# A four-layer graph network on one core: table fills in small pieces from SyncE, half of one fill a stage later, one norm computed again, new timetables

### Which function is being tuned?

```python
N, E = 100000, 25000                     # nodes (rows of 128 floats), edges; dst is sorted, src isn't
edge_index = stack([src, dst])
h = relu(layernorm(x)); x = x + L0(h)    # weighted sums into src rows of h[dst], plus a scaled h
h = relu(layernorm(x)); x = x + L1(h)    # two SAGE layers: relu(mean of h[src] over dst @ W_l.T + b + h @ W_r.T)
h = relu(layernorm(x)); x = x + L2(h)    # per-edge MLP of h[src], h[dst], edge_attr; mean over dst; update MLP, layernorm
h = relu(layernorm(x)); x = x + L3(h)    # relu(h @ W_self.T + b + mean of h[dst] over src @ W_n.T + b_n)
```

### What does the change do?

- Fills: each chunk's fill becomes 2 to 8 DMAs of 256 KB, issued by SyncE, each after a step of the chunk's stream (`FILL`), where it was one DMA of 1 or 2 MB from ScalarE.
- `sums`: sage1 and sage2 now fill columns 0 to 127 (26 MB each) and mlp fills columns 128 to 255 (52 MB). The contiguous run of each write becomes 512 bytes, where it was 2 KB.
- `h2s`, the normed source rows that mlp stored and final loaded (13 MB each way), is gone: final loads the rows themselves and norms them again (`s_` steps on VectorE and ScalarE).
- `TIMES` is new for all six stages. Periods, before and after: gcn 8877, 8991; sage1 6708, 6484; sage2 6746, 6286; mlp 9000, 8994; mean 6895, 6594; final 7700, 7700.

```diff
-def fill_rows(eng, table, a, b, row, filled, c):
-    to = table[:, a:b].rearrange("(c p z) f -> c p z f", p=P, z=ZR)[c]
-    eng.dma_start(to, row.unsqueeze(1).to_broadcast([P, ZR, b - a])).then_inc(filled, 16)
-def fill_half(eng, table, k, half, filled, c):
-    w = ZR * D
-    to = table.rearrange("(c p z) f -> c p (z f)", p=P, z=ZR)[c][:, half * w:(half + 1) * w]
-    eng.dma_start(to.rearrange("p (n f) -> p n f", f=CH),
-                  k.zero[:, :].unsqueeze(1).to_broadcast([P, w // CH, CH])).then_inc(filled, 16)
+def fill_rows(eng, table, a, b, row, filled, c, z=0, rows=ZR):
+    to = table[:, a:b].rearrange("(c p z) f -> c p z f", p=P, z=ZR)[c][:, z:z + rows, :]
+    eng.dma_start(to, row.unsqueeze(1).to_broadcast([P, rows, b - a])).then_inc(filled, 16)
+def fill_nodes(steps):
+    return [Node(f"fill{q}", SYNC, 100, after=((step, 0, 0),), main=False) for q, step in enumerate(steps)]
...
 # gcn
+        FILL = ("weigh", "x_mean_var", "x_norm", "y", "lead", "match", "combine", "keep")
-                if name == "fill":                      # ScalarE
-                    fill_rows(act, tb.node, W1, WT, k.b12[:, :], e.filled, i * G + c)
+                if name.startswith("fill"):             # SyncE
+                    q = int(name[4:])
+                    sp.wait_ge(e.done[c], at.after(i, FILL[q]))
+                    fill_rows(sp, tb.node, W1, WT, k.b12[:, :], e.filled, i * G + c, 2 * q, 2)
...
 # sage1: FILL = ("x1", "combine"); sage2: FILL = ("mix", "combine")
-                    fill_half(act, tb.sums, k, 0, e.filled, i * G + c)
+                    fill_rows(sp, tb.sums, 0, D, k.zero[:, 0:D], e.filled, i * G + c, 4 * q, 4)
...
-                    fill_half(act, tb.sums, k, 1, e.filled, i * G + c)
+                    fill_rows(sp, tb.sums, 0, D, k.zero[:, 0:D], e.filled, i * G + c, 8 + 4 * q, 4)
...
 # mlp: FILL = ("x2s", "x1d", "x2d", "msg")
+                    fill_rows(sp, tb.sums, D, 2 * D, k.zero[:, 0:D], e.filled, i * G + c, 4 * q, 4)
-                if name == "put_h2s":
-                    sp.wait_ge(e.done[c], at.after(i, "s_norm"))
-                    put(kept_h2s, tb.h2s, gs, i, c)
...
 # final
+                 + ln("s_", after=(("get_side", 1, 0),))
-                sp.dma_start(flat(h2[c][:, :, :]), chunk_rows(tb.h2s, i, c)).then_inc(e.side_in[c], 16)
+                norm_vector(nc, dve, e.done[c], at, i, "s_", name, e.b[c], x2[c])
+                norm_scalar(nc, act, e.done[c], at, i, "s_", name, e.b[c], k.eps[:, :], h2[c], x2[c], ACT.Relu)
```

More of the change, by code:

```diff
@@ L48 @@
 TIMES = {
-    "gcn": (8877, (
[28 rows of a table removed]
-    )),
[22 rows of a table removed]
-    )),
[22 rows of a table removed]
-    )),
-    "mlp": (9000, (
[26 rows of a table removed]
-    )),
-    "mean": (6895, (
[24 rows of a table removed]
+    "gcn": (8991, (
[28 rows of a table added]
+    )),
[23 rows of a table added]
+    )),
[23 rows of a table added]
+    )),
+    "mlp": (8994, (
[30 rows of a table added]
+    )),
+    "mean": (6594, (
[24 rows of a table added]
     )),
     "final": (7700, (
[13 rows of a table removed]
[15 rows of a table added]
     )),
@@ L437, in __init__ @@
         self.x2s = edge_rows("x2_src")
-        self.h2s = edge_rows("h2_src")
         self.x2d = edge_rows("x2_dst")
@@ L456, in __init__ @@
         self.b12 = sb("b12", [P, 2 * D], F32)
-        self.zero = sb("zero_row", [P, CH], F32)
+        self.zero = sb("zero_row", [P, W1], F32)
         self.ones = sb("ones", [P, P], BF16)
@@ L1073, in gcn_phase @@
                  + fetch_nodes(4, "y")
-                 + [Node("lead", VECTOR, 2100, after=(("get_keys", 1, 0), ("add1", 1, 0))), Node("dup", VECTOR, 160), Node("leader", VECTOR, 160),
-                    Node("fill", SCALAR, 450, after=(("leader", 0, 0),), main=False)]
-                 + edge_tail(False, None, bank="edge")
+                 + [Node("lead", VECTOR, 2100, after=(("get_keys", 1, 0), ("add1", 1, 0))), Node("dup", VECTOR, 160), Node("leader", VECTOR, 160)]
+                 + edge_tail(False, None, bank="edge") + fill_nodes(FILL)
                  + [Node("get_keys", SYNC, 450, after=(("match", 0, 0),), main=False)])
@@ L1118, in _ @@
                 sp.wait_ge(e.kept[c], RD * 16 + 1)
+            sp.wait_ge(e.filled, NCH * len(FILL) * 16)
             for d in range(len(dn.slots)):
@@ L1184, in step @@
                 norm_scalar(nc, act, e.done[c], at, i, "x_", name, e.b[c], k.eps[:, :], h[c], x[c], ACT.Relu)
-                if name == "fill":
-                    fill_rows(act, tb.node, W1, WT, k.b12[:, :], e.filled, i * G + c)
                 edge_scalar_tail(nc, act, e, name, i, c, e.comb[c][:, :, 0:D])
             rounds(step, plan)
-            act.wait_ge(e.filled, NCH * 16)
         @block.tensor
@@ L1210, in sage1_phase @@
         L = range(G)
+        FILL = ("x1", "combine")
         nodes = (ln("x_", after=(("get_xs", 1, 0),), norm_after=(("put_h", 1, 0),))
@@ L1218, in sage1_phase @@
                  + [Node("put_h", SYNC, 900, after=(("h_norm", 0, 0),), main=False),
-                    Node("lead", VECTOR, 2100, after=(("get_keys", 1, 0), ("add1", 1, 0))), Node("dup", VECTOR, 160), Node("leader", VECTOR, 160),
-                    Node("fill", SCALAR, 450, after=(("leader", 0, 0),), main=False)]
-                 + edge_tail(True, SCALAR)
+                    Node("lead", VECTOR, 2100, after=(("get_keys", 1, 0), ("add1", 1, 0))), Node("dup", VECTOR, 160), Node("leader", VECTOR, 160)]
+                 + edge_tail(True, SCALAR) + fill_nodes(FILL)
                  + [Node("get_keys", SYNC, 450, after=(("match", 0, 0),), main=False)])
@@ L1246, in step @@
                 c = s
+                if name.startswith("fill"):
+                    q = int(name[4:])
+                    sp.wait_ge(e.done[c], at.after(i, FILL[q]))
+                    fill_rows(sp, tb.sums, 0, D, k.zero[:, 0:D], e.filled, i * G + c, 4 * q, 4)
                 if name == "get_xs" and not is_last(i):
@@ L1362, in sage2_phase @@
         L = range(G)
+        FILL = ("mix", "combine")
         nodes = ([Node("turn", TENSOR, 440, after=(("get_h", 1, 0),)),
@@ L1366, in sage2_phase @@
                  + fetch_nodes(2, "mix")
-                 + [Node("relu", SCALAR, 590, after=(("put_g", 1, 0),)), Node("put_g", SYNC, 450, after=(("relu", 0, 0),), main=False),
-                    Node("fill", SCALAR, 450, after=(("relu", 0, 0),), main=False)]
-                 + edge_tail(True, VECTOR, match_after=(("get_keys", 1, 0),))
+                 + [Node("relu", SCALAR, 590, after=(("put_g", 1, 0),)), Node("put_g", SYNC, 450, after=(("relu", 0, 0),), main=False)]
+                 + edge_tail(True, VECTOR, match_after=(("get_keys", 1, 0),)) + fill_nodes(FILL)
                  + [Node("get_keys", SYNC, 450, after=(("match", 0, 0),), main=False)])
@@ L1497, in mlp_phase @@
         L = range(G)
+        FILL = ("x2s", "x1d", "x2d", "msg")
         nodes = ([Node("turn_g", TENSOR, 440, after=(("get_g", 1, 0),)), Node("gT", SCALAR, 590),
@@ L1502, in mlp_phase @@
                  + ln("s_")
-                 + [Node("put_h2s", SYNC, 450, after=(("s_norm", 0, 0),), main=False),
-                    Node("turn_s", TENSOR, 440), Node("srcT", SCALAR, 590),
+                 + [Node("turn_s", TENSOR, 440), Node("srcT", SCALAR, 590),
                     Node("x1d", VECTOR, 1100, after=(("fetch3", 1, 0), ("get_y", 1, 0)))]
@@ L1507, in mlp_phase @@
                  + [Node("get_x", SYNC, 450, after=(("s_norm", 0, 0), ("put_x2s", 0, 0)), main=False),
-                    Node("get_g", SYNC, 450, after=(("turn_s", 0, 0), ("put_h2s", 0, 0)), main=False),
+                    Node("get_g", SYNC, 450, after=(("turn_s", 0, 0),), main=False),
                     Node("turn_d", TENSOR, 440), Node("hT", SCALAR, 590), Node("mix_d", TENSOR, 1350), Node("relu_d", SCALAR, 590),
@@ L1518, in mlp_phase @@
                     Node("msg", VECTOR, 690, after=(("put_h2d", 0, 0),))]
-                 + edge_tail(True, VECTOR, match_after=(("get_keys", 1, 0), ("add1", 1, 0)))
+                 + edge_tail(True, VECTOR, match_after=(("get_keys", 1, 0), ("add1", 1, 0))) + fill_nodes(FILL)
                  + [Node("get_keys", SYNC, 450, after=(("match", 0, 0),), main=False)])
@@ L1534, in mlp_phase @@
         gathered2 = [sem(f"gathered_w{c}") for c in L]
-        kept_x2s, kept_h2s, kept_x2d, kept_h2d = ([sem(f"kept_{n}{c}") for c in L] for n in ("x2s", "h2s", "x2d", "h2d"))
+        kept_x2s, kept_x2d, kept_h2d = ([sem(f"kept_{n}{c}") for c in L] for n in ("x2s", "x2d", "h2d"))
         block = ctx.enter_context(nc.Block())
@@ L1562, in step @@
                     sp.wait_ge(e.done[c], at.after(i, "turn_s"))
-                    sp.wait_ge(kept_h2s[c], (i + 1) * 16)
                     load(e.side_in, gs, tb.g1s, i + 1, c)
@@ L1587, in _ @@
             for c in L:
-                for kept in (kept_x2s, kept_h2s, kept_x2d, kept_h2d):
+                for kept in (kept_x2s, kept_x2d, kept_h2d):
```

(15 more changed lines are left out.)

### What did one profiled run look like?

How to read it: one execution, slowest core, us unless ns; L and a number is a source line. 1 busy time by engine, 2 the same in 40 slices (tenths; PEclk the granted TensorE clock), 3 DMA queues, 4 the chain that set the end, 5 groups by cost and what they waited for, 6 DMA issues and landing times. The chain is left out here.

```text
span 6000.1 us, 85249 instructions
## 1 busy us (share of the span) xinstructions
PE 4156.4 (69%) x24252; PEld 3236.5 (54%) x24252; DVE 4045.4 (67%) x19392; ACT 3464.4 (58%) x8552; POOL 3899.8 (65%) x3227
## 2 busy tenths in 40 slices
PE   6337676776566666877775988888688886554554
PEld 4225555555455454765663666666477675343444
DVE  7447787776698775765664877777588886444443
ACT  0027676766576665765664767677488786232332
POOL 6766677662376665666664677776367774766765
PEclk9758888788688777998886999999799998676676
DMA  9935766664487765566665676776355552433332
GB/s 241 321 107 153 200 177 190 179 171 131 128 223 194 191 172 149 149 184 177 182 165 158 178 200 189 198 207 154 89 132 132 125 130 51 145 109 110 121 110 69
DMA packets 778478, 958.28 MB, mean 160 GB/s; under 512 B 126370, under 2 KB 474924, under 8 KB 777938
## 3 DMA queue, kind: packets, MB, share of 16 engines
q1 hardware_dynamic: 277544, 445.43, 22.8%
q0 software_dynamic: 224000, 235.91, 22.6%
q10 hardware_dynamic: 276460, 271.51, 14.0%
HBM read 411.76 MB, written 546.79 MB: 160 GB/s over the span
## 5 line engine op out<-in xcount | busy, mean ns | idle before, releaser
L1038 POOL DMA_INDIRECT node<-sage_comb,leadd x400 | 648.5, 1621 | 428.6 <-DMA node<-sage_comb,leadd 296.6
L1038 POOL DMA_INDIRECT node<-gcn_comb,leads x200 | 325.1, 1625 | 227.1 <-ACT gcn_comb L1061 104.4
L1038 POOL DMA_INDIRECT sums<-mean_comb,leads x200 | 329.9, 1650 | 174.7 <-DMA sums<-mean_comb,leads 98.7
L1038 POOL DMA_INDIRECT sums<-mlp_same,leadd x200 | 324.8, 1624 | 130.2 <-issue 57.9
L354 PE MATMUL final_p<-ident,final_h 128*128 128x128 f32 x400 | 95.8, 410 | 349.7 <-ACT final_h L348 134.9
L484 POOL DMA_INDIRECT sage_agg<-node,gidx x200 | 208.1, 1041 | 193.9 <-POOLq L780 104.1
L354 PE MATMUL gcn_p<-ident,gcn_dh 128*128 128x128 f32 x792 | 138.8, 313 | 280.5 <-ACT gcn_dh L348 280.5
L354 PE MATMUL sage_p<-ident,sage_dh 128*128 128x128 f32 x924 | 172.2, 319 | 213.6 <-ACT sage_dh L348 204.6
L348 ACT ACTIVATE sage_dh<-sage_dx,sage_dn_shift,sage_dn_rstd 128x128 f32<-128x128 f32 x616 | 253.0, 482 | 82.0 <-DVE sage_dn_shift L337 81.4
L1928 POOL DMA_INDIRECT out<-final_y,final_rows_s x200 | 204.2, 1021 | 141.3 <-DVE final_y L2081 82.9
L361 PE MATMUL gcn_p<-wT,gcn_dhT 128*128 128x128 f32 x1056 | 212.0, 329 | 118.4 <-ACT gcn_dhT L913 75.2
(11 more groups left out here) (350 smaller groups left out, 16419.0 us busy)
## 6 DMA issues: line engine op xcount, KB each, us to landing
node<-b ACTq DMA_DIRECT2D x50, 2048.0 KB
sums<-zero_row ACTq DMA_DIRECT2D x100, 1024.0 KB
node<-zero_row ACTq DMA_DIRECT2D x50, 1152.0 KB
sage_krow<-key_rows SPq DMA_DIRECT2D x100, 256.0 KB, 5.6
sage_dx<-in_x SPq DMA_DIRECT2D x77, 256.0 KB, 6.6
out<-sage_dy SPq DMA_DIRECT2D x77, 256.0 KB, 3.8
gcn_dx<-in_x SPq DMA_DIRECT2D x66, 256.0 KB, 8.6
out<-gcn_dy SPq DMA_DIRECT2D x66, 256.0 KB, 6.0
```

Of the source, the lines that this page charges most:

```text
L1038: pool.indirect_dma_start(table, bass.IndirectOffsetOnAxis(ap=leads[:, i * G + c, t:t + 1], axis=0), e.comb[c][:, t, :], None, element_off ...
```

### How fast was the old version?

| | before |
|---|---|
| median of three runs | 5944.01 us (5940.93 to 5975.46) |
| profiled execution, its span | 6001.9 us, 6000.1 us |
| PE, DVE, ACT, POOL busy | 4156.4 (69%), 4045.4 (67%), 3464.4 (58%), 3899.8 us (65%) |
| mean granted TensorE clock | 0.836 |
| DMA | 958.28 MB in 778478 packets, 160 GB/s |
| DMA queues, share of 16 engines | SyncE 22.8%, GpSimd 22.6%, ScalarE 14.0% |

### What did the forecast say?

GpSimd's instruction queue was taken to come nearest to setting the time between setup and the last stage. Terms gcn 0, sage1 -30, sage2 -35, mlp +10, mean -25, final +5 sum to -75 us: 5870 us, range 5785 to 5965.

### Did it help?

New time over old: 0.9629, so faster.

The changed kernel takes 5744.34 us (median of four) against 5959.74 us for the kernel before on the same chip: ratio 0.9629, 95% interval 0.9567 to 0.9691, so 3.7% faster and below the range of the prediction. The ratio compares the means of the fast executions, so it leaves out one of the four of the changed kernel, 6970.58 us at a granted clock of 0.734 against 0.85 in the others.

A forecast was written before the change was run, and what follows sets the result against it.

The forecast's parts named there:

- priced by the periods: All stages: new periods alone would give gcn +15, sage1 -28, sage2 -57, mlp -1, mean -37, together -108 us; not fully believed.
- the norm cost: Final stage: norms made again replace a load, +5 us.
- mostly beside GpSimd's path: Gcn: fill issues taken off ScalarE, which sat 51 us behind them, mostly do not shorten GpSimd's path; term 0.
- 39 MB more traffic: Mlp stage: the added traffic, at a DMA share of 0.67, costs +10 us.
- Forecast -30, -35 and -25: The terms in us for the stages sage1, sage2 and mean, in that order.
- the DMA rings: SAGE stages: 297 us of GpSimd's adds waiting for earlier adds' DMAs, so what shares the rings with them matters.
- The sage2 period of 62.9 us: Sage2: it lies below GpSimd's 64.6 us a round, a reason not to believe all of the periods' gain.
- The strongest way to the other side: 512-byte pieces crowd mlp, SyncE issues loads late: 50 us lost in mlp, 60 in gcn, 45 won elsewhere, 6010 us.

### Why was the prediction right about the direction and wrong about the size?

**The outcome.** The kernel runs a setup and six stages: gcn, sage1, sage2, mlp, mean and final. It became 3.7% faster, and the largest part of that comes from the new timetables, which change the order in which each engine issues its steps. With the new order and none of the new fills the kernel took 5830 us against 5967 (ratio 0.976). The rest of the gain, to 5744 us, came with the new fills in the new order: against the old code in that order, the spans of the profiled executions were shorter by 41 us in gcn, 20 in sage1, 31 in sage2 and 22 in setup. With the new fills and the old order the kernel took 5992 us (1.005), but that is a loss of 120 us in sage1, where SyncE waited at badly placed fills, against 138 us won in the other stages. So the two parts need each other, and the fills are worth more than that total says.

**The range was missed because the order of steps was priced by the periods.** The prediction worked out what each stage would gain if it scaled with the period of its timetable, cut that down, and forecast 75 us where the medians fell by 215. The order had no term of its own, and the period does not tell it. Final kept its period of 7700 and its time fell from 902 to 808 us; gcn's period rose by 1.3% and its time fell from 1187 to 1062; mlp's stayed and its time rose from 1020 to 1085.

**Final: the norm cost next to nothing, as forecast (5 us); the gain was not seen.** In the new order final took 803 us with the stored norms loaded and 808 with them made again, a difference smaller than the 12 us or so within which a stage repeats. But in the old order TensorE waited 102.5 us for the loads of source rows, and GpSimd 83 us for the results. Moving two of these loads forward in SyncE's order, and nothing else in that stage, brought final from 902 to 827 us. That wait stood in the trace before; the prediction put the effect of the order on final at nothing, without a reason. What made the loads late in the old order is open: with the same two loads put back in the new order, as far behind their use as in the old table, final stayed at 805 us. The other 24 us between 827 and 803 were not traced.

**Gcn: the step that failed is that ScalarE's fill issues lay "mostly beside GpSimd's path", a term of 0.** They lay on it. ScalarE stood some 57 us behind its issues, and GpSimd 104.4 us for the sums that ScalarE copies out. The six ways that were run, in us:

| gcn | 2 MB from ScalarE | 2 MB from SyncE | 256 KB from ScalarE | 256 KB from SyncE |
|---|---|---|---|---|
| old order | 1187 | 1280 | - | 1110 |
| new order | 1103 | - | 1093 | 1062 |

Small fills from SyncE alone gain 77 us, the new order alone 84, both 125: they remove in part the same wait (GpSimd's for ScalarE is 104.4 us before, 24.9 with the fills moved, 6.6 with the order new, 3.9 with both). Pieces are needed since a whole fill delays the stores behind it (in the old order ScalarE then waited 174 us for them; in the new order it was not run); SyncE is needed since ScalarE waits behind its own issues even with pieces (88 us). The Trainium skill, DMA: Bandwidth & Descriptors, section "Issuing engines are not separate DMA queues", says that starting DMAs from another engine saves only the sequencer's time to start them, which is usually small beside the DMA itself. The trace agrees for most fills and not for all: the issue of a 2 MB fill took 0.52 us in the median, and up to 8.44 behind others, where such a fill landed 15.0 us after its issue (median, from SyncE).

**Mlp: the sign was right, the reason wrong.** Ten us were forecast for 39 MB more traffic. The fills cost nothing that can be read: with them and the old order mlp took 1016 us at a DMA share of 0.83, 1020 without them at 0.67. The order cost it: 1094 us with the new order and no fills. Ten times VectorE waited for a dense stream's input, 69.5 us in all, since SyncE came to that load late; with the load moved forward mlp took 1046 us. The cause of the remaining 26 us was not tested; in that run GpSimd waited 67.5 us for earlier adds to land, against 41.9 before.

**Sage1, sage2, mean: the sum was right, in part by luck.** Forecast -30, -35 and -25, measured -22, -47 and -20: 89 us for 90. But the new order without the new fills gave only 2, 17 and 23 us, so the periods were no measure of these stages either. In sage1 the gain came only when the fills were changed in the new order. In sage2 the fills gave 37 us alone. What the prediction said of the DMA rings is borne out: GpSimd's wait for earlier adds in sage2 fell from 167 to 118 us with the fills alone. The sage2 period of 62.9 us lay below the 64.6 us that the prediction added up for GpSimd's instructions in a round, and that was no obstacle to a gain.

**The strongest way to the other side was real, but it cost nothing here that shows.** SyncE waiting in order for a fill's step and issuing loads late is what cost sage1 120 us when the fills were put into the old order: SyncE stood 556 us at fills there. In the changed kernel it stood 13 us at fills in sage1; in gcn and sage2 it still stood 234 and 117 us, and both became shorter.

**Left open.** Setup took 335 to 337 us in the three kernels with the new fill code and 359 to 360 in the three with the old, though its own steps are the same; GpSimd's gathers there take 1.00 us each against 1.17. The width of the zero tile was tried and is not the cause. So 22 or 23 us of the gain have no explanation.

### What carries over to other kernels?

When engines issue in a fixed order, the order is a cost of its own: read which load or store each engine waited for, and how often per round, before weighing bytes or periods. Two waits on loads that came back almost every round here (8 times up to 13.7 us; 10 times, 69.5 us in all) went away, but for one of 26 us, when two load issues were moved in SyncE's order in the one stage and a single one in the other, with 75 and 39 us gained. Moving the issue is the test. A large DMA without hurry held up both the engine that issued it and what stood behind it: cut it into pieces, and give it to an engine with nothing else to compute. Then look where the pieces stand, since an issuer that waits in order at a piece holds up the loads behind it (120 us in sage1 in the old order).

### What did the runs show that was not expected?

- A 2 MB DMA of 2048 runs of 1 KB took 0.52 us to issue when it stood alone and 6.67 us right behind others, and the issuing engine's instructions waited up to 7.1 us. The same fill in 256 KB pieces still held ScalarE up to 5.7 us at a time.
- 512-byte writes were no burden: 52 MB of them raised the DMA share of mlp from 0.67 to 0.83 and its rate from 181 to 233 GB/s with no loss of time. By the share of SyncE's queue in mlp (33.5% before, 50.8% with them) that is an estimate of 0.173 x 1016 us x 16 engines over 102,400 writes, about 27 ns each or 19 GB/s per engine. The 2 KB writes of sage1 before (52 MB at 17.2% of 840 us) come to 23 GB/s in the same way. The Trainium skill, DMA: Bandwidth & Descriptors, section "Specifications", gives 512 bytes as the least transfer for the full rate; the trace does not quite agree, as the 512-byte writes ran at some four fifths of the rate of the 2 KB ones.
- The same gather instruction of GpSimd took 1.17 us in setup (mean of 200) in three kernels and 1.00 in three others, with no edit in that stage beyond the zero tile, and in one of the latter not even that.
